# The row maximum of the attention scores: one reduction over 1024 columns in place of two over 512

**Profiler page.** The page is one execution under the profiler, slowest core; times in us unless marked ns, Lnnn a source line. Parts: engine busy times, 40 slices in busy tenths (PEclk is TensorE's granted clock), DMA queues, the critical chain, the costliest instruction groups (busy, mean ns, idle before and its releaser), DMA issues. The chain is left out here.

```text
span 421.6 us, 14510 instructions
## 1 busy us (share of the span) xinstructions
PE 396.5 (94%) x5363; PEld 269.9 (64%) x5363; DVE 336.6 (80%) x717; ACT 302.8 (72%) x658; POOL 289.7 (69%) x284
## 2 busy tenths in 40 slices
PE   4979998999999999999999999999999999999994
PEld 2656665556766767676666566666767767665563
DVE  4777887899799999899654377898999899864666
ACT  3767877778688878878864247688788878875424
POOL 2586888998888788877715346677777777761425
PEclk9998999999999999999999999999999999999999
DMA  7840000000000000000000000000000000000012
GB/s 192 306 111 3 2 5 2 3 2 2 11 12 9 15 9 8 12 13 9 8 9 14 0 2 2 9 9 8 15 9 8 15 10 8 14 6 14 7 37 64
DMA packets 21059, 10.45 MB, mean 25 GB/s; under 512 B 13252, under 2 KB 20224, under 8 KB 20992
## 3 DMA queue, kind: packets, MB, share of 16 engines
q1 hardware_dynamic: 20384, 9.32, 8.1%
q10 hardware_dynamic: 608, 0.21, 0.2%
HBM read 6.38 MB, written 1.05 MB: 18 GB/s over the span
## 5 line engine op out<-in xcount | busy, mean ns | idle before, releaser
L679 PE MATMUL psum<-wqkv_sb,h_t 128*128 128x512 f32 x192 | 93.4, 597 | 0.1
L476 POOL TENSOR_TENSOR qr<-rot 128x1024 f32<-128x1024 f32 x32 | 75.8, 2370 | 21.0 <-DVE rot L2131 16.7
L485 POOL TENSOR_TENSOR qr<-qr,inv 128x1024 f32<-128x1024 f32 x32 | 60.9, 1903 | 28.0 <-ACT inv L1481 28.0
L2139 DVE TENSOR_REDUCE ss<-sq 128x16 f32<-128x1024 f32 x32 | 38.9, 1216 | 14.1 <-ACT sq L1470 14.1
L2159 DVE TENSOR_REDUCE neg_max<-psum 128x4 f32<-128x512 f32 x64 | 41.2, 685 | 5.0 <-PE psum L679 4.0
L679 PE MATMUL psum<-z_t,w_sb 128*128 128x512 f32 (+1 forms) x96 | 44.7, 595 | 0.0
L1497 ACT ACTIVATE probs<-probs 128x512 f32<-128x512 f32 x62 | 38.0, 631 | 7.3 <-DVE probs L2166 6.4
L679 PEld LDWEIGHTS psum<-wqkv_sb,h_t 128*128 128x128 f32 x192 | 31.6, 191 | 17.4 <-issue 17.0
L2131 DVE TENSOR_TENSOR rot<-psum,cos_t 128x1024 f32<-128x1024 f32 x32 | 39.1, 1222 | 2.9 <-PE psum L679 1.9
L1441 ACT ACTIVATE gelu<-psum,columns 128x512 f32<-128x512 f32 (+1 forms) x24 | 16.5, 686 | 34.4 <-PE psum L679 34.4
L2166 DVE TENSOR_TENSOR probs<-psum,neg_max 128x512 f32<-128x512 f32 x62 | 39.7, 680 | 0.2
(11 more groups left out here) (157 smaller groups left out, 929.0 us busy)
## 6 DMA issues: line engine op xcount, KB each, us to landing
wqkv_sb<-in_L_ffn_wqkv SPq DMA_DIRECT2D x1, 1536.0 KB, 10.0
hcat<-middle SPq DMA_DIRECT2D x32, 32.0 KB
hcat<-middle SPq DMA_DIRECT2D x32, 31.8 KB
out_x<-pong SPq DMA_DIRECT2D x7, 128.0 KB, 1.8
x_in<-in_L_attn_x SPq DMA_DIRECT2D x2, 384.0 KB, 4.6
w_sb<-in_L_ffn_w SPq DMA_DIRECT2D x1, 682.0 KB
cos_base<-rotary_cos SPq DMA_DIRECT2D x1, 512.0 KB, 5.2
sin_base<-rotary_sin SPq DMA_DIRECT2D x1, 512.0 KB, 7.0
```

Source lines behind the costliest of these rows:

```text
L476: pool.tensor_tensor(o, a, b[:, :, ::-1, :], ALU.add).then_inc(s["add_ready"], 1)
L485: pool.tensor_tensor(a, a, inv[:, :].unsqueeze(2).to_broadcast([P, 2 * AH, DH]), ALU.mult).then_inc(s["qr_ready"], 1)
L679: return pe.matmul(o, w, m, start=start, stop=stop, skip_group_check=skip)
L2139: dve.tensor_reduce(ss[:, 0:4 * AH:2], sq[:, :].rearrange("p (h e) -> p h e", e=DH), AX.X, ALU.add).then_inc(s["ss_ready"], 1)
```

**Timings so far.**

| what | value |
|---|---|
| time, median of three runs | 421.37 us |
| span of the profiled execution | 421.6 us |
| PE busy | 396.5 us (94%) |
| DVE busy | 336.6 us (80%) |
| ACT busy | 302.8 us (72%) |
| POOL busy | 289.7 us (69%) |
| DVE row maxima (L2159), 128x4 from 128x512 | 64, 685 ns each, 41.2 us busy |
| DVE subtractions (L2166), 128x512 | 62, 680 ns each, 39.7 us busy |
| ACT exponentials (L1497), 128x512 | 62, 631 ns each, 38.0 us busy |
| ACT copies of 128x1024 (L1489 and L1513) | 32 each, 1024 and 1018 ns each |

**Computes.**

```python
bq = q.reshape(b, h, w, WINDOW, d) * QK_SCALE
...
sim = jnp.einsum('bhwid,bhwjd->bhwij', bq, bk)
...
mask = (i < j) | (i > j + WINDOW) | (j == -1)
sim = jnp.where(mask, -jnp.finfo(sim.dtype).max, sim)
attn = jax.nn.softmax(sim, axis=-1)
out = jnp.einsum('bhwij,bhwjd->bhwid', attn, bv)
```

**Patch.** A new function `row_max_of_all` reduces all eight heads of a tile in one instruction over both banks. It waits for the scores and for both subtractions of the tile before, and adds 2 to the semaphore that the two old instructions raised by 1 each, so that everything behind it keeps its waits. It replaces the two calls everywhere but for each layer's last tile in `drain`. The subtractions stay in two halves.

```diff
+                def row_max_of_all(n, par):
+                    N = base + n
+                    wait(dve, s["sc_done"], N + 1)
+                    wait(dve, s["sub_ready"], 2 * N)
+                    dve.tensor_reduce(neg_max[:, :], p_sc.rearrange("p (c k) -> p c k", k=P), AX.X, ALU.max, negate=True
+                                      ).then_inc(s["max_ready"], 2)
+
                 def subtract_max(n, par, a, halves=1):
                     N = base + n
                     wait(dve, s["max_ready"], 2 * N + a + 1)
...
                 def attn_step(k, par):
                     staged(normalise_o, k, par, -1)
-                    staged(row_max, k, par, 0, 0)
-                    staged(row_max, k, par, 0, 1)
+                    staged(row_max_of_all, k, par, 0)
                     staged(subtract_max, k, par, 0, 0)
                     staged(subtract_max, k, par, 0, 1)
...
                 def drain():
                     k, last = NT - 2, NT - 1
                     normalise_o(k - 1, 1)
-                    row_max(k, 0, 0)
-                    row_max(k, 0, 1)
+                    row_max_of_all(k, 0)
...
-                    row_max(0, 0, 0)
-                    row_max(0, 0, 1)
+                    row_max_of_all(0, 0)
...
-                    row_max(1, 1, 0)
-                    row_max(1, 1, 1)
+                    row_max_of_all(1, 1)
...
-                    row_max(2, 0, 0)
-                    row_max(2, 0, 1)
+                    row_max_of_all(2, 0)
```

**Estimate beforehand.** The prediction took a closed chain through VectorE and ScalarE in the attention loop to set the period. 25 tiles at 0.06 us add 1.5 us to 421.4, giving 422.9 us, 8 times in 10 between 421.9 and 423.5.

**Effect.** Run time went up by 0.79%.

The changed kernel took 424.52 us (median of five runs, 424.38 to 425.71) beside 421.51 us for the kernel before in the same five rounds: a ratio of 1.0079 with an interval of 1.0066 to 1.0091, about 3.0 us more. The kernel is slower.

The account below looks back on a forecast made before the run.

Parts of the forecast that it names:

- removing an instruction gains almost nothing: VectorE's row maximum: the pair of reductions shows 1.29 us, one reduction over 1024 columns should take 1.22 us.
- the subtraction starts 0.06 us later: Attention loop: the first subtraction needs the whole reduction, so maximum to subtraction becomes 1.26 us in place of 1.20.
- the later subtraction is the only term: Attention loop: exponentials and everything behind them shift by the subtraction's 0.06 us a tile; no other delay was counted.
- the closed chain runs through VectorE and ScalarE and not through TensorE: Attention loop, 8.14 us a tile: row maximum, subtraction, exponentials to squares, sum of squares and normalisation set the period.
- 25 tiles pay and the others little: Of 30 merged tiles, 25 in the two steady loops pay 0.06 us each, 1.5 us; 5 at starts or drains little.

**Why the prediction was right or wrong.**

The prediction was 422.9 us with a range of 421.9 to 423.5. The direction was right, the size was not: measured were 424.5 us, 3.0 us more than before in place of 1.5.

**The main cause.** The loop's period hangs on how soon VectorE's row maximum follows TensorE's scores and how soon the first subtraction follows the maximum. The change lengthened both by about 0.06 us a tile, and the period went from 8.154 to 8.263 us. The first term: the new reduction's result is needed whole, so the first subtraction can no longer overlap the second maximum and starts 1.26 us behind the start of the maximum in place of 1.20. The second term: the reduction raises its semaphore by 2, and no instruction with such a raise carried a wait of its own here; its wait for the scores went to a separate semaphore instruction, and the reduction started 0.14 us behind the end of the scores in place of 0.08. With the same merged reduction raising by 1, the period was 8.216 us and the kernel took 423.22 us beside 421.11 for the kernel before (ratio 1.0048). With the two old reductions raising by 2, they were 8.205 us in the second layer and 423.46 us (1.0047). So each term alone is about half of the longer period. In the time each shows rather more than half of the change's 1.0079, within the scatter.

**That removing an instruction gains almost nothing: right.** The pair of 512 columns showed 1.29 us, the one reduction of 1024 columns 1.23 us, but what followed the pair had begun 0.09 us before its shown end. The Trainium skill, in "VectorE: DVE Perf Modes", section "Rules for kernel authors", advises for chained operations of VectorE not to fuse them for speed, and to minimise their count and not the semaphores. As for the count, this case went the other way: 30 instructions fewer went with 0.79% more time, and what was waited for and the size of a raise account for it.

**That the subtraction starts 0.06 us later: right.** 1.26 us from maximum to subtraction were forecast and measured, in place of 1.20. That this distance is on the path was shown by a kernel that kept both reductions but let the first subtraction wait for both: 1.33 us in place of 1.20, and 424.43 us in place of 421.11.

**That the later subtraction is the only term: wrong, and the step that failed.** The prediction took it that the next maximum starts 0.02 us behind the end of the normalisation (VectorE's instruction ahead of it), as before, and so put the start of the merged reduction, with its waits and its raise by 2, at nothing. In the changed kernel the distance from the start of the normalisation to that of the maximum was 0.77 us in place of 0.71. Without that second term the sum for the period holds: 8.154 + 0.06 = 8.214 us, and the kernel that raises by 1 has 8.216 us. Its time was 2.1 us above the kernel before, where 1.5 us were forecast; of these 0.6 us the runs show no cause. The Trainium skill, in "Perfetto Trace Analysis", section "Identifying Dependency Chains", says that instructions waiting on multiple engines may have semaphore instructions inserted ahead of them with the additional conditions. The trace agrees: the old reduction had one such instruction of 21 ns for its second wait, which was long met. The wait that mattered was the one left on the reduction itself, and the change moved that one too; with the second wait left out of the code it did not come back, and the kernel took 424.56 us.

**That the closed chain runs through VectorE and ScalarE and not through TensorE: wrong in one link.** The normalisation's end at 296.95 and the scores' end at 296.89 lie close together, and the prediction saw only the first. The maximum started 0.71 us after the normalisation; in three tiles at the start of the second layer's loop, where the scores were early, it started 0.61 us after it. In the steady loop it started 0.08 us behind the end of the scores in every tile, while its distance from the normalisation went from 0.70 to 0.77 us. So the last release there is TensorE's. The chain is maximum, subtraction, exponentials, TensorE's transposes of them, TensorE's work in its written order up to the next scores, then the maximum: TensorE started the transposes 0.26 us ahead of the exponentials' end before and 0.38 us after, had to wait for them that much longer, and then took 4.41 us to the end of the next scores both times. That chain has the subtraction in it as well, so the first term stood on the path all the same, but the second did only because the scores are what is waited for. In those early tiles of the changed kernel the distance was 0.61 to 0.64 us, and the raise cost 0.04 us at most. The semaphore instruction ended 0.09 us behind the scores both in the steady loop and in an early tile, whether the normalisation had ended or not.

**That 25 tiles pay and the others little: right in the sum, in part by luck.** 25 periods at 0.11 us make 2.7 us, and from the first maximum to the last the changed kernel's trace is 2.71 us longer. But the 18 steady periods measured hold only 1.97 us of it. The first four periods of the second layer's loop, which were counted in full, paid 0.14 us together, as the scores came early there, and the first four periods of the first layer, mostly tiles at the start that were put at nothing, paid 0.35 us. The time grew by 3.0 us; what is over lies within its scatter (the ratio's interval reaches from 2.8 to 3.8 us).

**What to carry to other kernels.**

Before merging two instructions of a pipelined engine, read the distances from start to start, not the durations: what is lost is the overlap of the first consumer with the second producer, and on a closed chain it comes back in every turn. Then look at what the merged instruction carries beside its work: keep its raise at 1 and renumber the counts that others wait for, so that the wait that is met last stays on the instruction. Here even that left the merged kernel 0.5% slower than the one with two reductions. And where two releases of an instruction end within 0.1 us of each other, as the normalisation and the scores did here, treat both as critical.

**What the runs showed of the hardware.**

- A raise by 2 in place of 1 delayed the instruction by 0.06 us where its wait was met late (it started 0.14 us behind the end of the scores in place of 0.08, with reductions of 512 and of 1024 columns alike; 0.15 us with a single wait), which lengthened the loop's period by 0.05 us. It cost nothing in the second of two back-to-back reductions, whose waits were met long before (1.21 us from the start of the pair to the subtraction with raises by 1 or 2). The records of these kernels show the waits moved to a separate semaphore instruction; whether the chip or the program's encoding asks for that, the runs do not tell.
- Two VectorE instructions that do not depend on each other started 0.61 us apart although each shows 0.68 us; one that needs the other's result started 0.03 to 0.04 us behind its shown end. A subtraction that waited for the newest result in place of the one before started 0.12 us later (1.33 us in place of 1.20 behind the start of the maximum), and that is the price of such a wait here.
